# A decoder's mLSTM stage: head statistics in three slots, and the mask product of each step issued six times

### Which function is being tuned?

```python
log_fg = log_sigmoid(fgate_preact[..., 0])
cs = cumsum(log_fg, axis=-1)
fg_mat = cs[..., :, None] - cs[..., None, :]
log_D = where(tril, fg_mat + igate_preact[..., 0][..., None, :], -inf)
max_log_D = max(log_D, axis=-1, keepdims=True)
D = exp(log_D - max_log_D)
C = einsum('bhsd,bhtd->bhst', q, k / sqrt(DH)) * D
normalizer = maximum(abs(sum(C, -1)), exp(-max_log_D))
h = einsum('bhst,bhtd->bhsd', C / (normalizer + EPS), v)
# per head, over its 16 values
mu, var = mean(h), mean(square(h - mu))
out = (h - mu) * rsqrt(var + LN_EPS) * outnorm_weight
x = layernorm(x + out)
```

### What does the change do?

`ml_heads` is divided into `ml_centre` (mean, subtraction) and `ml_spread` (square, variance). The first runs behind the product of step 2, the second behind that of step 3, `ml_norm` stays behind that of step 1, and `ml_moments` goes from step 3 to step 0 of the chunk after. `m` and `v` of the next chunk change places in the order of `psX`. The mask product is issued six times, each with `start=True`, so that each overwrites what the one before left in the bank.

```diff
-MP = ["x", "pre", "cum", "a", "v", "m"]
+MP = ["x", "pre", "cum", "a", "m", "v"]
+AGAIN = 6
-MSLOT = {(0, 1): "x", (1, 0): "pre", (2, 0): "cum", (2, 1): "a", (3, 0): "v", (3, 1): "m"}
+MSLOT = {(0, 1): "x", (1, 0): "pre", (2, 0): "cum", (2, 1): "a", (3, 0): "m", (3, 1): "v"}
...
 def ml_logits(c, u, t):
...
-                pe.matmul(dec.rearrange("p (a k) -> p a k", a=8), cmask[:, 0:P], spread(m.unsqueeze(1), [P, 8, SEQ]),
-                          start=True, stop=False, skip_group_check=True)
+                for _ in range(AGAIN):
+                    pe.matmul(dec.rearrange("p (a k) -> p a k", a=8), cmask[:, 0:P], spread(m.unsqueeze(1), [P, 8, SEQ]),
+                              start=True, stop=False, skip_group_check=True)
                 pe.matmul(dec, dd[:, u, 0, t * P:(t + 1) * P], dd[:, u, 1, :], start=False, stop=True,
                           skip_group_check=True).then_inc(M["logit"], 1)
...
-            def ml_heads(c, u):
+            def ml_centre(c, u):
                 hb3 = tmp[:, u, :].rearrange("p (g d) -> p g d", g=32)
-                sq3 = tmp2[:, :].rearrange("p (g d) -> p g d", g=32)
                 chain.link(dve.tensor_reduce(hmu, hb3, AX.X, ALU.add))
                 chain.link(dve.tensor_scalar(hmu, hmu, 1.0 / 16, None, ALU.mult))
                 chain.link(dve.tensor_tensor(hb3, hb3, head(hmu), ALU.subtract))
+
+            def ml_spread(c, u):
+                hb3 = tmp[:, u, :].rearrange("p (g d) -> p g d", g=32)
+                sq3 = tmp2[:, :].rearrange("p (g d) -> p g d", g=32)
                 chain.link(dve.tensor_tensor(sq3, hb3, hb3, ALU.mult))
                 chain.link(dve.tensor_reduce(hvar, sq3, AX.X, ALU.add))
                 dve.tensor_scalar(hvar, hvar, 1.0 / 16, 1e-6, ALU.mult, ALU.add).then_inc(M["var"], 1)
...
+                    if i == 0 and c > 1:
+                        ml_moments(c - 2)
                     if i == 1 and c:
                         ml_norm(c - 1, 1 - u)
-                        ml_heads(c - 1, 1 - u)
+                    if i == 2 and c:
+                        ml_centre(c - 1, 1 - u)
                     if i == 3 and c:
-                        ml_moments(c - 1)
+                        ml_spread(c - 1, 1 - u)
```

More of the change, by code:

```diff
@@ L223 @@
 SEGMENTS = [(0, N_MID), (N_MID, N_END)]
-ML_AT = {NT - 1: ["x", "pre"], NT: ["cum", "a"], NT + 1: ["v", "m"]}
+ML_AT = {NT - 1: ["x", "pre"], NT: ["cum", "a"], NT + 1: ["m", "v"]}
 def items_at(seg, n):
@@ L1118, in _ @@
                 if c + 1 < NCH:
-                    for ph in (("x",), ("pre",), (), ("v", "m"))[i]:
+                    for ph in (("x",), ("pre",), (), ("m", "v"))[i]:
                         ml_prepare(c + 1, 1 - c % 2, ph)
@@ L1462, in _ @@
                 ml_body(c, c % 2, c < NCH - 1)
+            ml_moments(NCH - 2)
             ml_norm(NCH - 1, 1)
-            ml_heads(NCH - 1, 1)
+            ml_centre(NCH - 1, 1)
+            ml_spread(NCH - 1, 1)
             ff_weights()
```

### What does the profiler show before the change?

The page is one execution under the profiler, slowest core; times in us unless marked ns, Lnnn a source line. Parts: engine busy times, 40 slices in busy tenths (PEclk is TensorE's granted clock), DMA queues, the critical chain, the costliest instruction groups (busy, mean ns, idle before and its releaser), DMA issues.

```text
span 1298.3 us, 39378 instructions
## 1 busy us (share of the span) xinstructions
PE 1052.0 (81%) x16327; PEld 748.1 (58%) x16327; DVE 794.3 (61%) x2013; ACT 598.5 (46%) x888; POOL 641.5 (49%) x595
## 2 busy tenths in 40 slices
PE   5889888878888546999988998998998732999990
PEld 2555566655565433666656665665666531888870
DVE  2556573444544585677778877788777842544445
ACT  4565643233333102666756656565657410444434
POOL 4455440233333453565656667675857433344443
PEclk9899976555555555999999989999999955999995
DMA  7010001111211100000000000000000201211117
GB/s 208 18 36 19 3 2 67 66 67 75 83 67 73 51 1 1 3 3 4 3 4 11 11 7 15 7 16 5 17 9 13 89 25 39 60 59 57 57 35 194
DMA packets 47302, 51.21 MB, mean 39 GB/s; under 512 B 5556, under 2 KB 35765, under 8 KB 46790
## 3 DMA queue, kind: packets, MB, share of 16 engines
q1 hardware_dynamic: 33304, 22.66, 6.2%
q10 hardware_dynamic: 9504, 17.58, 3.6%
q0 software_dynamic: 4320, 8.47, 1.9%
HBM read 20.55 MB, written 28.58 MB: 38 GB/s over the span
## 4 chain that ended last, share of the span: by engine, by line
PE 54%; DVE 21%; ACT 10%; issue 7%; POOL 6%; DMA 1%; SPq 0%; ACTq 0%; POOLq 0%; DVEq 0%
PE psS L950 7%; PE psT L777 6%; PE psS L767 5%; PE psV L792 4%; DVE small L1298 4%; PE psV L964 4%; POOL sS L578 3%; PE psX L731 3%; PE psV L896 3%; PE psT L867 3%; ACT sS L1037 3%; PE psV L798 3%; DVE rec L1304 3%; PE psS L754 2%; PE psX L679 2%
## 5 line engine op out<-in xcount | busy, mean ns | idle before, releaser
L578 POOL TENSOR_TENSOR sS<-sS,small 128x512 f32<-128x512 f32 x320 | 327.4, 1046 | 269.2 <-DVE small L1298 268.3
L1298 DVE TENSOR_REDUCE small<-sS 128x16 f32<-128x1024 f32 x160 | 194.7, 1217 | 147.4 <-ACT sS L1037 146.9
L1037 ACT COPY sS<-psS 128x1024 f32<-128x1024 f32 x160 | 162.4, 1015 | 155.2 <-PE psS L767 154.9
L777 PE MATMUL psT<-cst,sS 128*128 128x128 f32 x1280 | 181.0, 286 | 0.7 <-ACT PT L1042 0.7
L777 PEld LDWEIGHTS psT<-cst,sS 128*128 128x128 f32 x1280 | 142.8, 145 | 63.6 <-issue 55.7
L1042 ACT ACTIVATE PT<-psT 128x1024 f32<-128x1024 f32 x160 | 165.0, 1031 | 10.9 <-PE psT L777 10.9
L1304 DVE RECIPROCAL rec<-psV 128x128 f32<-128x128 f32 x160 | 151.8, 949 | 8.9 <-PE psV L798 8.3
L792 PE MATMUL psV<-PT,kv 128*32 128x64 f32 x5120 | 106.9, 225 | 19.6 <-DVE q L1305 15.0
L657 POOL DMA_INDIRECT yg<-kv x71 | 69.0, 972 | 106.4 <-DVE kv L1532 104.5
L767 PE MATMUL psS<-kv,q 32*64 32x256 f32 x2560 | 114.7, 415 | 2.9 <-ACT q L1031 1.9
L792 PEld LDWEIGHTS psV<-PT,kv 128*32 128x32 f32 x5120 | 81.6, 111 | 48.3 <-issue 36.2
(11 more groups left out here) (200 smaller groups left out, 1746.6 us busy)
## 6 DMA issues: line engine op xcount, KB each, us to landing
xg<-filler ACTq DMA_DIRECT2D x66, 260.0 KB, 2.4
kv<-xg SPq DMA_DIRECT2D x71, 65.0 KB
kv<-in_w_e SPq DMA_DIRECT2D x1, 2736.0 KB, 10.4
xs<-in_x SPq DMA_DIRECT2D x8, 256.0 KB, 2.8
vm<-in_ctx SPq DMA_DIRECT2D x8, 256.0 KB, 3.2
ctxT<-yg SPq DMA_DIRECT2D x8, 256.0 KB, 4.5
sS<-yg SPq DMA_DIRECT2D x8, 256.0 KB, 5.1
out<-xres SPq DMA_DIRECT2D x8, 256.0 KB, 2.8
```

The costliest lines, as they stand in the source:

```text
L578: g.tensor_tensor(p, p, spread(rmax[n % 3][:, 8 * h:8 * h + 8].unsqueeze(2), [P, 8, SEQ]), ALU.subtract).then_inc(A["shifted"], 1)
L777: mm = pe.transpose(psT[:, j * P:(j + 1) * P], sS[:, n % 4, j * P:(j + 1) * P], ident)
L1037: act.copy(sS[:, n % 4, :].rearrange("p (i k) -> p i k", i=ROWS), sS_bank[:, :, 0:256]).then_inc(A["copied"], 1)
L1298: dve.tensor_reduce(rmax[n % 3], sS[:, n % 4, :].rearrange("p (h k) -> p h k", h=16), AX.X, ALU.max).then_inc(A["peak"], 1)
```

### How long did it take before?

| | before |
|---|---|
| time, 3 runs (us) | 1299.58, 1311.30, 1311.77; median 1311.3 |
| the profiled execution: time, span (us) | 1300.62, 1298.3 |
| mean granted TensorE clock, whole span | 0.835 |
| busy over the span: PE, DVE, POOL, ACT | 81%, 61%, 49%, 46% |
| 200 to 440 us (mLSTM stage): PE busy | 201.7 us of 240 |
| 200 to 440 us: DVE busy | 107.5 us of 240 |
| 200 to 440 us: granted TensorE clock, in stretches of 20 us | 0.50 to 0.61, mean 0.55 |
| 900 to 920 us (attention stage): granted clock | 1.00 |

### What happened to the run time?

New time over old: 0.9709, so faster.

| | before | after |
|---|---|---|
| time, 4 runs each (us) | 1299.13 to 1311.77, median 1305.44 | 1265.36 to 1268.93, median 1267.65 |
| ratio, 95% interval | | 0.9709 [0.9643, 0.9774] |
| the profiled execution: time, span (us) | 1300.62, 1298.3 | 1268.93, 1267.0 |
| mean granted TensorE clock | 0.835 | 0.886 |
| first mask product to the end of the mLSTM stage (start of the transpose behind it) | 199.99 to 438.74: 238.8 us | 197.97 to 399.62: 201.7 us |

The kernel is 3% faster, and the mLSTM stage is 37 us shorter. In the two profiled executions the stage starts 2 us sooner and 7.8 us come back in the stage behind; the spans differ by 31.3 us. Times of the kernel before are medians of its fast runs: in the first round of experiments two of thirteen, at 1314.5 and 1314.9 us, count as slow and are left out.

A forecast was written before the change was run, and what follows sets the result against it. TensorE's queue order and clock were taken to bound the kernel. With shorter waits, added products and a clock full three quarters of the stage, chunks go from 30.7 to 27 us, 30 us less in all: 1281 us, range 1246 to 1322.

The forecast's parts named there:

- the two waits: TensorE's waits per mLSTM chunk, 3.83 us behind the head statistics and 1.66 us before the `m` transpose; 4.5 us should go.
- the five added products: Five more mask products in each of four steps per chunk, costing 8.6 us per chunk at clock 0.50, 4.3 at full.
- The head statistics between the normalisation and the next product: Six VectorE operations per chunk no longer delay the next product; about 3.0 of TensorE's 3.83 us wait should go.
- `m` before `v`: The `m` transpose waited 1.66 us for ScalarE's copies of `v`; with `m` first about 1.5 us per chunk goes.
- The clock: TensorE's granted clock, mostly 0.50 from 200 to 440 us, was expected full for about three quarters of the mLSTM stage.
- the two gaps: TensorE's waits of 3.83 and 1.66 us per chunk; their removal, with dense columns in every step, should raise the clock.
- the light products behind 361 us: Products after the clock's rise at 361 us, in which the prediction saw the clock fall again.
- The way to the other side: Mask products do not lift the clock, or only in bursts, and are paid at 0.50: 1335 us; slower by over 1%: 0.18.

### Why was the prediction right, and where its steps were off?

1281 us with a range of 1246 to 1322 was forecast, and 1267.65 us was measured. The main cause is the new order of the work on VectorE and in the bank `psX`, not the added products. With the order alone and a single mask product the kernel took 1269.6 us, ratio 0.972, against 0.971 for the whole change. With the six products alone it took 1304.45 us against 1305.97 us, ratio 0.997 [0.993, 1.002].

**The sum, by its terms.** A chunk of the mLSTM stage was forecast to go from 30.7 to 27 us. In the steady part it went to 27.3 us (two chunks in 54.63 us). The prediction took 4.5 us per chunk for the two waits, and by its forecast of the clock about 0.8 us more for the five added products than they give back. Measured in steady chunks, the order gave 3.5 us (61.42 to 54.44 us in two chunks with the order alone) and the products cost 0.1 us more (54.44 to 54.63 us). So the net of the products was right and small: they add 11.7 us of TensorE's time in two chunks, and mixes, `dd` and scores shrink by 10.9 us.

**From the chunk to the kernel there was some luck.** The gain of a steady chunk was multiplied by eight, to 30 us, in a stage taken as 245 us long (it is 238.8). The stage fell by 37.1 us, as its early chunks gained 6.5 us each, and 7.8 us came back at its end, where the first products behind it waited 18.39 us instead of 10.42 us for VectorE, which itself waits there for GpSimdE's sum. The forecast had neither, and the two partly cancel. The last wait is longer because the stage now ends 0.7 us after GpSimdE starts on the chunk before the last, instead of 8.5 us.

**The head statistics between the normalisation and the next product.** About 3.0 of 3.83 us of waiting was to go. In the changed kernel 1.7 us went: 2.15 us are left with the clock up, where TensorE arrives at the wait sooner. With the same order and one product, at the low clock, 0.64 to 1.34 us were left, so there the step held.

**`m` before `v` was the term mis-sized.** It was given 1.5 us per chunk, the wait of 1.66 us. Alone, with nothing else of the change, it made a chunk 5.1 us shorter (51.15 us for two against 61.42) and the kernel 1267.47 us (ratio 0.974), which is the whole gain. It did so by the clock: with no added product it rose from 0.56 to 0.70 in those chunks, and TensorE's busy time in the stage fell from 201.25 to 168.1 us with the same products, its idle time only from 37.5 to 33.9 us. That the exchange has this effect is shown; that the gap as such had held the clock down is not, since with the head statistics spread as well the same gap is gone and the clock is 0.56.

So the parts do not add up. `m` before `v` alone gives the gain by busy time. With the head statistics spread as well and one product, idle time in the stage falls by 21.6 us and busy time by 10.9 us, and the kernel takes 1269.6 us. Six products then raise the clock to 0.75 in steady chunks and use up what it gives. The exchange is not needed either: with `v` first, the statistics spread, six products and the moments at step 2, the kernel took 1267.72 us (ratio 0.973). That the order carries the result is shown; which of its parts is the cause within the whole change has no single answer. The spread statistics with `v` first and one product were not run.

**The clock.** It was forecast full for about three quarters of the stage. The mean from 200 to 400 us is 0.80, which is full for 0.6 of that time, since a clock of 0.50 counts when it is not: (0.80 - 0.50) / 0.50. The reason given was two things together, the two gaps gone and dense products in every step. The dense products do it without the other: six of them with both waits in place had 0.75. Both gaps shortened with one product had 0.57, and there TensorE was busy without a gap (by its modelled ends) for 20 us at a clock of 0.50. The prediction also read that the clock fell in the light products behind 361 us; those 128x16 products ran at 1.00, and it fell in the mixes behind them, between 364.10 and 366.10 us. The Trainium skill, page "TensorE: Matmul & The Clock Gate", section "What's actually happening", says that a hardware block sets the clock by how busy TensorE has been recently, with 1.2 and 2.4 GHz as the two levels. The two levels agree with windows of 0.50 and 1.00 here; the busy row of a profile did not tell which of them would be granted, since it was at 2.00 of 2 us in windows of either level.

**The way to the other side** was that the products are paid at the low clock, 1335 us (33 us more than 1311 us would be 1344). It was not seen. With six products and nothing else the kernel took 1304.45 us, the clock rose to 0.75 even with both waits in place, and paid for them.

**What the prediction did not see** is the new place of the moments behind step 0, where VectorE waits for GpSimdE in front of a product. In the change itself VectorE stands still 3.2 us there in a steady chunk, but the place makes the order matter: with `v` before `m` in the changed kernel it stood still about 7 us in each chunk (35.0 us in five times), and the kernel took 1290.74 us. With the moments two steps later it took 1267.72 us. That move alone is worth the 21 to 23 us between the two.

Left open: why the order alone leaves the clock at 0.56 in steady chunks where `m` before `v` alone has 0.70.

### What carries over to other kernels?

A short wait in the middle of TensorE's work can be worth more than its own length where the clock is at its low level for most of the stage: price it also by what the products behind it would take at the full clock, and give that price a range, since here the same wait was worth 5.1 us a chunk alone and brought no rise of the clock beside a second change. Added products that lift the clock are a trade with the work that they take, and the profile gives both sides: here 11.7 us against 10.9 us in two chunks, so take the order first and count the products last. Work that waits for another engine should not stand in an in-order queue ahead of work that the bottleneck needs: look for a wait listed as "issue" that ends when another engine's result lands. A gain in a stage can come back at its end, where the slower engines still have their last chunk: here 7.8 of 37 us did.

### What did the runs show of the hardware that was not expected?

- A stretch of 20 us of TensorE at 100% busy (by its modelled ends) was granted a clock of 0.50 throughout, in the kernel with the new order and one mask product. A kernel with the same products in the same order, and the head statistics of VectorE in one piece, had 1.00 from 309 to 315 us with the same busy share.
- Very different kernels ended within 7 us of each other: one product at a clock of 0.57 (1269.6 us), three at 0.70 (1263.0), six at 0.80 (1267.7), six with `v` first and later moments at 0.87 (1267.7), and one product with `m` first and the old layout of the head statistics at 0.66 (1267.5; this one and the one with later moments ran on another chip), each clock a mean from 200 to 400 us.
